# AdaLN block: projection and statistics by halves, feed-forward from slot 9, an end of 12 steps, and Silu there

## The chip, the cores and the metric

The kernel runs on 1 core of one Trainium2 chip. Times are device microseconds of the whole launch. TensorE (PE), VectorE (DVE), ScalarE (ACT), GpSimd (POOL) and SyncE (SP) each run their own instruction list in order and wait for one another on semaphores.

## The reference

The block takes `x` of shape (2, 2048, 256), 32 tiles of 128 tokens, and computes (cut to what matters):

```python
h = _layernorm(x) * (1 + ca) + sa
# attention part: a selective scan over each sequence
u = silu(conv3(layer_norm(h, ln_w, ln_b) @ in_proj_W.T) + conv_b)        # 96 channels
dbc = u @ x_proj_W.T                                                     # delta_r (6), B (16), C (16)
delta = softplus(delta_r @ dt_proj_W.T + dt_proj_b) * 0.001
state[t] = exp(delta * A) * state[t-1] + delta * B * u                   # 16 states per channel
y = sum_n(C * state) + u * D_param
x = x + ga * (y @ out_proj_W.T + h)
# feed-forward part
h = _layernorm(x) * (1 + cb) + sb
logits = h @ router_w.T;  e = argmax(logits);  s = sigmoid(max(logits))  # 8 experts, top 1
gate, up = split((h * s) @ gate_up_proj[e]);  routed = (up * silu(gate)) @ down_proj[e]
shared = silu(h @ shared_gate_w) * (h @ shared_up_w) @ shared_down_w
return x + gb * (shared + routed)
```

## The kernel before, in words

**Stages.** After a preparation (about 70 us) come four walks of 24 slots each, one per chunk of 512 tokens of both sequences (8 tiles: tiles 0 to 3 of the first sequence, 4 to 7 of the second). A slot is one scan tile: TensorE spreads B over 128 rows (L1614), DVE multiplies in PSUM (L1221) and scans (L1228, a third scan buffer allows POOL to lag by two), POOL multiplies by C (L595), TensorE sums the states (L1623), ACT makes the decays (L848) and keeps the last state (L854). After the walks come numbered end steps for the rest of the shared feed-forward, with the routing of tokens to experts from step 8 on, and then the routed phase of 39 tiles (`step5`), which starts when the row numbers are known and the first rows are gathered.

**What else lies in a walk.** In walk c: the preparation of chunk c+1 (convolution L1566, projections L1576 and L1579, softplus on ACT and DVE), the splitting of expert weights on ACT and POOL (L926, L632), the output projection of chunk c-1 and its addition to `x` on DVE (L1237) with statistics (L1240), and the shared feed-forward of chunk c-1, one tile every three slots. All of it is put in slots by tables of numbers at the top of the file. `FIRST` is the slot in which the first tile of the feed-forward enters; its later parts follow 2 to 8 slots behind. POOL prepares the tile's input (L601, L602) two slots ahead, ACT normalises it (L865) two before that.

**Order.** Every engine walks through the same slots in its own list. So TensorE's broadcast for slot j+2 is the first thing of its slot j, and it waits for DVE's scan of slot j; what TensorE has behind it in that slot comes before the next broadcast. Nothing of a later slot passes a waiting instruction of an earlier one. In the end steps TensorE does for each step the gate and up products of one tile (12 bf16 matmuls of 512 columns, L1680 to L1682), the router (L1692), the transposes (L1666, L1687) and the down product (12 of 256 columns) of tiles one and two steps older. Before, `FIRST_END` is 19 (the first tile that enters after the walks), so 13 tiles are left; the last two end steps are interleaved with the first two routed ones.

**The activation.** `silu(g)*u` is made from a tanh there: ACT writes tanh(g/2) (L984), DVE computes (tanh+1)*u (L1469) and times g (L1470); the down weights carry a factor 0.5.

## Time and profile before

| | |
|---|---|
| median of 3 runs | 711.65 us (711.33 to 716.96) |
| the profiled execution | 713.52 us, its span 711.7 us, mean granted TensorE clock 0.951 |
| busy, share of the span | PE 84%, DVE 77%, ACT 47%, POOL 62% |
| walks 0, 1, 2, 3 | 69.92, 168.29, 252.78, 343.03, to the last scan at 423.86 us |
| end steps up to the routing | to 481.34 us |
| routing, with the last end steps | to the first gather of routed rows at 517.22 us |
| routed phase | to 711.7 us |

The stretches are read as follows: a walk goes from its first scan to the first scan of the next; the last ends with the start of the last scan. "The routing" begins with the first instruction of `one_hot` on DVE (L1341). A row of the profile gives start, duration, engine, line, operation, output and inputs, and in brackets the idle time before it with what ended it. A mean granted clock of 0.5 is TensorE's lower level, 1.0 its upper.

### The profile page before, as it was taken

To read this page: it belongs to the slowest core of one execution; us is meant where nothing else is said; L and a number is where in the kernel's file an instruction comes from. 1 tells how busy PE (TensorE), PEld (TensorE's weight loads), DVE (VectorE), ACT (ScalarE), POOL (GpSimd) and SP (SyncE) were. 2 spreads that over 40 slices of the span, in tenths; PEclk is the share of its full clock that TensorE was granted. 3 is DMA by queue.
4 is the path that set the end of the run, shared out by engine and by line. 5 is a ranking of instruction groups with operands and counts; after the bars stand their busy time and mean duration, and the time that the engine had idled before them with its cause. 6 is when DMAs were issued, how large, how long until landed. Compare 5 with 4: busy or idle time off the path is not lost.

```text
span 711.7 us, 11111 instructions
## 1 busy us (share of the span) xinstructions
PE 594.8 (84%) x3232; PEld 350.2 (49%) x3232; DVE 545.0 (77%) x1075; ACT 337.1 (47%) x706; POOL 441.7 (62%) x444
## 2 busy tenths in 40 slices
PE   4766767877867889988888799799679999999993
PEld 1442444343332345544455456575456666666662
DVE  4878998898878698889998987568846666666663
ACT  0358456688446665568554463453133333333330
POOL 1166786567998689987776782520077766666622
PEclk9899789999987999999999999999899999999998
DMA  7802222324656456454955559913043232222310
GB/s 220 227 1 83 77 80 60 105 77 127 210 167 185 138 159 186 141 172 153 308 176 166 181 171 381 419 54 129 30 118 101 88 88 86 72 85 89 85 32 9
DMA packets 58188, 96.75 MB, mean 136 GB/s; under 512 B 12008, under 2 KB 29683, under 8 KB 57012
## 3 DMA queue, kind: packets, MB, share of 16 engines
q1 hardware_dynamic: 49300, 80.27, 35.3%
q0 software_dynamic: 5616, 14.43, 7.1%
q10 hardware_dynamic: 3216, 1.35, 0.8%
q8 instruction: 30, 0.49, 0.3%
q14 instruction: 26, 0.21, 0.1%
HBM read 70.58 MB, written 26.35 MB: 136 GB/s over the span
## 4 chain that ended last, share of the span: by engine, by line
PE 52%; DVE 22%; issue 11%; ACT 7%; POOL 5%; DMA 2%; SPq 0%; DVEq 0%; POOLq 0%; ACTq 0%
PE PS L1680 9%; PE PS L1681 9%; PE PS L1682 9%; PE PS L1623 5%; DVE WR L1228 5%; DVE PS L1221 4%; PE PS L1687 3%; POOL WR L595 2%; PE PS L1666 2%; PE PS L1524 2%; PE PS L1558 2%; PE PS L1576 2%; PE PS L1566 1%; PE PS L1614 1%; DVE av L1272 1%
## 5 line engine op out<-in xcount | busy, mean ns | idle before, releaser
L595 POOL TENSOR_TENSOR WR<-WR 128x512 f32<-128x512 f32 x96 | 126.6, 1321 | 44.6 <-DVE WR L1228 41.7
L1228 DVE TENSOR_TENSOR_SCAN WR<-WR,PS 128x512 f32<-128x512 f32 x96 | 122.9, 1280 | 12.4 <-issue 5.9
L1623 PE MATMUL PS<-WR,CST 128*128 128x512 f32 x192 | 107.8, 644 | 5.1 <-POOL WR L595 3.0
L848 ACT ACTIVATE WR<-H,WR 128x512 f32<-128x512 f32 x96 | 68.7, 716 | 28.8 <-DVE WR L1228 28.6
L1614 PE MATMUL PS<-WR 96*128 96x512 bf16 x96 | 38.8, 405 | 50.3 <-DVE WR L1228 48.8
L649 POOL DMA_INDIRECT H<-xs,idin x39 | 39.1, 1003 | 60.6 <-DVEq L1406 49.0
L1496 DVE TENSOR_TENSOR av<-sg,PS 128x512 f32<-128x512 f32 x39 | 26.8, 688 | 65.1 <-ACT sg L1014 65.1
L666 POOL DMA_INDIRECT out<-yb,idout x39 | 39.6, 1015 | 50.0 <-DVE yb L1510 31.5
L1221 DVE TENSOR_TENSOR PS<-H,PS 128x512 f32<-128x512 f32 x96 | 65.7, 684 | 1.2 <-PE PS L1614 1.1
L1014 ACT ACTIVATE sg<-PS 128x512 f32<-128x512 f32 x39 | 23.3, 597 | 86.0 <-PE PS L1682 86.0
L1680 PE MATMUL PS<-WR,hT 128*128 x156 | 59.1, 379 | 0.7 <-issue 0.7
L1681 PE MATMUL PS<-WR,hT 128*128 x156 | 59.1, 379 | 0.0
L1682 PE MATMUL PS<-WR,hT 128*128 x156 | 59.1, 379 | 0.0
L1614 PEld LDWEIGHTS PS<-WR 96*128 96x128 bf16 x96 | 9.5, 99 | 77.6 <-DVE WR L1228 62.9
L1687 PE MATMUL PS<-CST,av 128*128 128x128 f32 x284 | 43.8, 278 | 4.0 <-DVE aT L1476 3.7
L1623 PEld LDWEIGHTS PS<-WR,CST 128*128 128x128 f32 x192 | 38.5, 205 | 16.2 <-POOL WR L595 7.2
L656 POOL DMA_INDIRECT H<-xr,idin x39 | 38.2, 979 | 11.9 <-issue 11.3
L1687 PEld LDWEIGHTS PS<-CST,av 128*128 128x128 f32 x284 | 35.5, 143 | 16.8 <-DVE av L1470 4.6
L1680 PE MATMUL PS<-WR,aT 128*128 x156 | 42.5, 273 | 1.1 <-DVE yb L1507 1.1
L1681 PE MATMUL PS<-WR,aT 128*128 x156 | 42.5, 273 | 0.0
L1682 PE MATMUL PS<-WR,aT 128*128 x156 | 42.5, 273 | 0.0
L1558 PEld LDWEIGHTS PS<-av,WR 128*128 128x128 f32 x192 | 26.1, 211 | 18.3 <-ACT av L744 14.6
(258 smaller groups left out, 1533.8 us busy)
## 6 DMA issues: line engine op xcount, KB each, us to landing
WR<-crows SPq DMA_DIRECT2D x64, 192.0 KB, 3.3
WR<-wsp SPq DMA_DIRECT2D x8, 1536.0 KB, 14.5
...
```

The lines of the kernel that those rows point to most:

```text
L595: nc.gpsimd.tensor_tensor(g[:, k % 2, :], hs[:, k % NH, :], cs[:, k % NCS, :], ALU.mult).then_inc(S["g"], 1)
L666: gp.indirect_dma_start(out=of, out_offset=bass.IndirectOffsetOnAxis(ap=idout[:, t:t + 1], axis=0), in_=yb[:, t % 2, :], in_offset=None, b ...
L848: nc.scalar.activation(dA[:, k % 2, :], dl(c, X), ACT.Exp, scale=Apar[:, i:i + 1]) \
L1221: ch.link(V.tensor_tensor(PS[:, i % 2, :], ww(c, X), PS[:, i % 2, :], ALU.mult))
L1228: V.tensor_tensor_scan(hs[:, k % NH, :], dA[:, k % 2, :], PS[:, i % 2, :], state[:, i:i + 1], ALU.mult, ALU.add).then_inc(S["sc"], 1)
L1558: last = T.matmul(PS[:, 7, X * P:(X + 1) * P], winT[:, m, k, :], zT[:, i % 2, b, k, :], start=(j == 0), stop=(j == n - 1))
L1614: T.matmul(PS[:, i % 2, :], sel[0:SR, i, :], parts(c, SR), start=True, stop=True) \
L1623: T.matmul(PS[:, 3, :], ident, g[:, (c * NTILE + i) % 2, :], start=(i in (0, NA)), stop=(i in (NA - 1, NTILE - 1))).then_inc(S["y"], 1)
L1680: T.matmul(o, lhs[:, 0, k, :], wh(k), start=(k == 0), stop=False)
L1681: T.matmul(o, lhs[:, 0, k, :], wl(k), start=False, stop=False)
L1682: last = T.matmul(o, lhs[:, 1, k, :], wh(k), start=False, stop=(k == n - 1))
L1687: last = T.transpose(PS[:, 6, k * P:(k + 1) * P], av[:, p, k * P:(k + 1) * P], ident)
```

## The change

The tables move work between slots and stages:

- `FIRST` goes from 15 to 9: the feed-forward of a chunk enters six slots (two tiles) earlier. `FIRST_END` becomes 21, so 11 tiles are left for the end instead of 13, and the end steps that stand alone go from 14 to 12 (`JOIN`). The bursts of chunk 3's transposes, and the routing, come two steps earlier.
- The output projection was in slots 1, 4, 7, 10 of the next walk. Pairs 0 and 1 (first sequence) are now made in slots 19 and 22 of the chunk's own walk, pairs 2 and 3 in slots 1 and 4 of the next. For chunk 3, pairs 2 and 3 are in end steps 0 and 1.
- The statistics are closed in two halves (slots 0 and 6, POOL's roots in 1 and 7, the mean terms in 2 and 8) where it was once (12, 12, 13).
- In walk 0 the convolution of chunk 2 moves from slots 19 and 22 to 17 and 20.
- Scaling and storing of finished rows move four slots forward in walks 2 and 3; in the end steps the scaling is in steps 6 and 7.
- In the end steps from 1 on ACT computes Silu, and DVE one product (silu(g)*2)*u.

The core of the diff:

```diff
-FIRST = 15
+FIRST = 9
-PROJ = {1 + 3 * k: k for k in range(U // 2)}
-STATS = 12
+PROJ_OWN, PROJ_NEXT = {19: 0, 22: 1}, {1: 2, 4: 3}
+STATS = (0, 6)
-CONV_NEXT = {0: (19, 22), 1: (17, 20)}
+CONV_NEXT = {0: (17, 20), 1: (17, 20)}
-BURST = {4 + k: 2 * k for k in range(U // 2)}
-JOIN = 14
+BURST = {2 + k: 2 * k for k in range(U // 2)}
+JOIN = 12
...
+            def roots_rows(f, h):
+                gp.wait_ge(S["rv3"], f * 2 + h + 1)
+                own = rs[:, 0, h * TPC:(h + 1) * TPC]
+                nc.gpsimd.tensor_tensor(own, own, expo[:, 0:TPC], ALU.pow).then_inc(S["sq3"], 1)
...
-                    nc.scalar.activation(sg[:, q % 2, :], PS[:, gate_bank(q), :], ACT.Tanh, scale=0.5).then_inc(S["sgs"], 1)
+                    nc.scalar.activation(sg[:, q % 2, :], PS[:, gate_bank(q), :], ACT.Silu if s >= 1 else ACT.Tanh,
+                                         scale=1.0 if s >= 1 else 0.5).then_inc(S["sgs"], 1)
...
-                if s in (6, 7, 8, 9):
-                    for u in range(TPC):
-                        scaled(NC - 2 + (s - 6) // 2, (s - 6) % 2 * TPC + u)
+                if s in (6, 7):
+                    for u in range(U):
+                        scaled(NC - 2 + s - 6, u)
...
+            def aggregate(f, h):
+
+                if f >= 1:
+                    v.wait_ge(S["n3"], f * U - (TPC if h == 0 else 0))
                 ch.wait()
+                for u in range(h * TPC, (h + 1) * TPC):
+                    ch.inc(V.bn_aggr(mv[:, 0, u, :], st[:, u, :]))
...
+            def mean_term(f, h):
+                v.wait_ge(S["sq3"], f * 2 + h + 1)
+                own = slice(h * TPC, (h + 1) * TPC)
+                V.scalar_tensor_tensor(nm[:, 0, own], mv[:, 0, own, 0], -1.0, rs[:, 0, own], ALU.mult, ALU.mult) \
+                    .then_inc(S["nm3"], 1)
...
+            def proj_slot(c, j):
+                if (fk := projected(c, j - 1)) is not None:
+                    proj_add(*fk, 5)
+                if c >= 1 and j in STATS:
+                    aggregate(c - 1, STATS.index(j))
+                if c >= 1 and j - 2 in STATS:
+                    mean_term(c - 1, STATS.index(j - 2))
...
-                if s == 8:
+                if s == 6:
                     one_hot()
...
-                    ch.link(V.scalar_tensor_tensor(av[:, p, :], sg[:, p, :], 1.0, PS[:, gate_bank(q) + 1, :], ALU.add, ALU.mult))
-                    V.tensor_tensor(av[:, p, :], av[:, p, :], PS[:, gate_bank(q), :], ALU.mult).then_inc(S["a"], 1)
+                    if s == 0:
+                        ch.link(V.scalar_tensor_tensor(av[:, p, :], sg[:, p, :], 1.0, PS[:, gate_bank(q) + 1, :], ALU.add, ALU.mult))
+                        V.tensor_tensor(av[:, p, :], av[:, p, :], PS[:, gate_bank(q), :], ALU.mult).then_inc(S["a"], 1)
+                    else:
+                        V.scalar_tensor_tensor(av[:, p, :], sg[:, p, :], 2.0, PS[:, gate_bank(q) + 1, :], ALU.mult, ALU.mult) \
+                            .then_inc(S["a"], 1)
```

Three places show how the instructions stand. The line numbers of the changed file differ a little from those of before.

On ACT in slot 18 of walk 0, from the decay of scan tile 19 to that of tile 20, before (L796, L805 and L801 are abs, exp and relu of the softplus, L736 the normalising of an input unit):

```order
L848 ACTIVATE WR<-H,WR 128x512
L854 ACTIVATE WR<-WR 128x1
L796 ACTIVATE WR<-WR 128x512
L805 ACTIVATE WR<-WR 128x512
L801 ACTIVATE H<-WR 128x512
L736 ACTIVATE sg<-H,nm,rs 128x256 x2
L752 ACTIVATE WR<-PS,WR 128x128 x2
L848 ACTIVATE WR<-H,WR 128x512
```

and now:

```order
L853 ACTIVATE WR<-H,WR 128x512
L859 ACTIVATE WR<-WR 128x1
L768 ACTIVATE WR<-PS,WR 128x512
L801 ACTIVATE WR<-WR 128x512
L810 ACTIVATE WR<-WR 128x512
L806 ACTIVATE H<-WR 128x512
L741 ACTIVATE sg<-H,nm,rs 128x256 x2
L757 ACTIVATE WR<-PS,WR 128x128 x2
L853 ACTIVATE WR<-H,WR 128x512
```

The reading of the convolution from PSUM (L763 before, L768 now) stands ahead of them instead of two slots later.

On POOL in slots 7 to 9 of walk 1 (L540 and L543 gate the residual rows, L549 and L553 split B, L632 splits weights, L595 is the scan tile's product), before:

```order
L543 TENSOR_TENSOR R<-R,tmp 128x256 x2
L549 TENSOR_TENSOR WR<-WR 96x512
L632 TENSOR_TENSOR WR<-WR 128x512
L595 TENSOR_TENSOR WR<-WR 128x512 x2
L553 TENSOR_TENSOR WR<-WR 32x512
```

and now:

```order
L545 TENSOR_TENSOR R<-R,tmp 128x256 x2
L551 TENSOR_TENSOR WR<-WR 96x512
L565 TENSOR_TENSOR rs<-rs,expo 128x4
L608 TENSOR_TENSOR H<-H,MODB 128x256
L609 TENSOR_TENSOR H<-H,MODB 128x256
L638 TENSOR_TENSOR WR<-WR 128x512
L602 TENSOR_TENSOR WR<-WR 128x512 x2
L555 TENSOR_TENSOR WR<-WR 32x512
```

The roots of the second half and the input of the first feed-forward tile stand between two scan tiles' products (L602 now).

On DVE in an end step with a burst, before, from the activation's products on:

```order
L1469 SCALAR_TENSOR_TENSOR av<-sg,PS 128x512
L1470 TENSOR_TENSOR av<-av,PS 128x512
L1430 TENSOR_TENSOR H<-PS,H 128x256 x2
L1476 TENSOR_TENSOR aT<-PS,aT 128x512
L1480 TENSOR_TENSOR R<-R,PS 128x256
```

and now:

```order
L1468 SCALAR_TENSOR_TENSOR av<-sg,PS 128x512
L1431 TENSOR_TENSOR H<-PS,H 128x256 x2
L1475 TENSOR_TENSOR aT<-PS,aT 128x512
L1479 TENSOR_TENSOR R<-R,PS 128x256
L1435 COPY LG<-PS 128x8 x2
```

One product is gone, the rest keeps its order. On ACT the one load of the function table of that part (before at the first routed tile, L1014) now stands ahead of the Silu of end step 1, and no other is added: the two tanh of the scores in step 5 follow without one.

## Rows read from the trace of the kernel before

**Rows 1.** Busy time by stretch (us): walks 0 to 3, end steps, routing, routed phase.

```profile
core 0: us, PE busy (x) PEld busy (x) DVE busy (x) ACT busy (x) POOL busy (x), PEclk, DMA share, GB/s
69.92:168.29 98.37, 73.63 (x288) 41.95 (x289) 89.98 (x166) 63.26 (x136) 67.12 (x65) 0.89 0.29 87
168.29:252.78 84.49, 65.97 (x192) 28.37 (x191) 66.94 (x91) 49.36 (x102) 72.86 (x71) 0.86 0.57 172
252.78:343.03 90.25, 80.77 (x418) 43.63 (x416) 82.04 (x131) 59.33 (x126) 76.78 (x78) 0.98 0.55 167
343.03:423.86 80.83, 69.94 (x398) 40.52 (x396) 74.65 (x120) 43.06 (x102) 58.05 (x56) 1.00 0.63 196
423.86:481.34 57.48, 52.97 (x414) 35.14 (x414) 36.62 (x92) 25.98 (x58) 21.59 (x28) 1.00 0.70 277
481.34:517.22 35.88, 28.39 (x187) 18.47 (x184) 30.55 (x71) 8.16 (x15) 0.00 (x0) 0.90 0.22 74
517.22:711.68 194.46, 179.92 (x1183) 119.29 (x1182) 113.77 (x238) 58.51 (x118) 116.88 (x117) 0.99 0.27 78
```

**Rows 2.** Busy time in the two halves of walk 1.

```profile
168.29:207.98 39.69, 31.69 (x78) 13.80 (x77) 30.86 (x39) 22.80 (x47) 37.88 (x40) 0.87 0.59 174
207.98:252.78 44.80, 34.27 (x115) 14.57 (x114) 36.08 (x52) 26.56 (x55) 34.98 (x32) 0.85 0.54 169
```

**Rows 3.** DVE groups by line: shapes, count, busy us, mean ns, idle before.

```profile
L1272 DVE SCALAR_TENSOR_TENSOR av<-sg,PS 128x512 f32<-128x512 f32 x18 | 12.2, 680 | 0.0
...
L1273 DVE TENSOR_TENSOR av<-av,PS 128x512 f32<-128x512 f32 x18 | 12.4, 686 | 0.6
...
L1282 DVE TENSOR_TENSOR aT<-PS,aT 128x512 bf16<-128x512 f32 x17 | 11.4, 669 | 0.5 <-ACT aT L878 0.5
...
L1286 DVE TENSOR_TENSOR hT<-PS,hT 128x256 bf16<-128x256 f32 x19 | 7.7, 404 | 0.1
...
L1276 DVE TENSOR_TENSOR R<-R,PS 128x256 f32<-128x256 f32 x17 | 6.9, 408 | 0.0
...
L1237 DVE TENSOR_TENSOR R<-R,PS 128x512 f32<-128x512 f32 x12 | 8.2, 685 | 8.4 <-PE PS L1649 7.9 <-PE PS L1646 0.4
...
L1240 DVE BATCH_NORM_STATS2 st<-R 128x6 f32<-128x256 f32 x24 | 9.0, 419 | 0.4
```

**Rows 4.** DVE in order of time, start, us: walks 0 and 1.

```profile
163.16 1.28 DVE L1228 TENSOR_TENSOR_SCAN WR<-WR,PS 128x512 f32<-128x512 f32 x1 [1.28 <-issue]
...
205.87 0.69 DVE L1237 TENSOR_TENSOR R<-R,PS 128x512 f32<-128x512 f32 x1 [4.37 <-PE PS L1649]
```

**Rows 5.** ACT in order of time, start, us: walk 0.

```profile
158.34 0.69 ACT L763 ACTIVATE WR<-PS,WR 128x512 f32<-128x512 f32 x1 [1.35 <-PE PS L1566]
```

**Rows 6.** POOL groups by line.

```profile
L601 POOL TENSOR_TENSOR H<-H,MODB 128x256 f32<-128x256 f32 x32 | 23.7, 741 | 15.1 <-ACT H L865 14.8
...
L602 POOL TENSOR_TENSOR H<-H,MODB 128x256 f32<-128x256 f32 x32 | 23.2, 726 | 2.5
...
L626 POOL TENSOR_TENSOR rs<-rs,expo 128x8 f32<-128x8 f32 x3 | 4.9, 1648 | 0.3
...
L534 POOL TENSOR_TENSOR rs<-rs,expo 128x2 f32<-128x2 f32 x16 | 11.6, 723 | 25.7 <-DVE rs L1081 25.2
```

**Rows 7.** DVE in order of time, end steps 6, 7 and 10.

```profile
468.02 0.69 DVE L1469 SCALAR_TENSOR_TENSOR av<-sg,PS 128x512 f32<-128x512 f32 x1 [1.91 <-PE PS L1682]
...
473.19 0.69 DVE L1469 SCALAR_TENSOR_TENSOR av<-sg,PS 128x512 f32<-128x512 f32 x1 [2.02 <-PE PS L1682]
...
491.68 0.69 DVE L1469 SCALAR_TENSOR_TENSOR av<-sg,PS 128x512 f32<-128x512 f32 x1 [0.21 <-DVE eidi L1365]
```

**Rows 8.** ACT in order of time: end step 2 and first routed tile.

```profile
440.42 0.60 ACT L984 ACTIVATE sg<-PS 128x512 f32<-128x512 f32 x1 [2.64 <-PE PS L1682]
...
522.71 1.28 ACT L1014 ACT_TABLE_LOAD   x1
```

**Rows 9.** DVE, line 1102: duration ns min/median/max.

```profile
L1102 DVE SCALAR_TENSOR_TENSOR WR<-WR x8: 692/1080/1642, 63.0 to 322.4; 128x512 f32<-128x512 f32 x8
```

178 lines of the change are left out of this document (76 added, 102 removed).

## The prediction

> **What bounds the kernel now.** I first cut the span into stages with the table of busy times [rows 1]. In walks 0, 2 and 3 DVE is busy 89.98 of 98.37, 82.04 of 90.25 and 74.65 of 80.83 us: what it gets more to do lengthens them. Walk 1 is another case: DVE 66.94, TensorE 65.97, POOL 72.86 of 84.49 us, nobody near full. The end steps are TensorE's: 52.97 of 57.48 us, at the upper clock throughout. The routing is DVE's: 30.55 of 35.88. The routed phase, 194.46 us with TensorE at 179.92, is touched by nothing here; it starts as soon as the row numbers are there. So the question is one of exchange: two tiles leave a stretch where TensorE sets the pace, and enter walk 1.
>
> Then I cut walk 1 in two [rows 2]. Up to 207.98 POOL is busy 37.88 of 39.69 us, nearly without a gap; after it DVE leads with 36.08 of 44.80, so 8.7 us are open. Single waits show what else holds it: before the last addition of the projection DVE sat idle for 4.37 us, behind TensorE [rows 4], and over all 12 such additions in the walks 8.4 us [rows 3]. The mean clock of walk 1 is 0.86 [rows 1], so part of TensorE's work there ran at the lower level.
>
> **The end.** A step of the end is read from two products of the activation, 468.02 and 473.19 [rows 7]: 5.17 us, in a step that also has a burst (one more group of transposes and one more router). The removed steps have none; I take 4.7 us for one, between that and the 4.1 us (52.97/13) that comes out if TensorE's whole busy time is spread over 13 tiles. Two steps: 9.4 us. Two projection pairs leave the end too. On DVE a pair costs 0.69 + 2 x 0.42, about 1.5 us [rows 3]; on TensorE it is a handful of matmuls, bounded by 0 and that, and I take 0.9. One of these 0.9 comes back, since the pair of slot 22 now stands ahead of the last sum of states, which y waits for: net -0.9. The closing of the statistics in halves lets ACT normalise 4 and 4 tiles instead of 2 and 6, and removes the wait for the roots in step 3; against it, POOL now has the second roots ahead of the input of tile 23, for which TensorE waits in step 2. TensorE is idle for 4.5 us in this stretch [rows 1]; I let it lose 1.0 of them (bounds: 3 less, 2 more).
>
> The Silu: each end step from 1 on saves one DVE operation of 0.69 us [rows 3]. While TensorE leads that buys nothing: the product waited 1.91 and 2.02 us for it [rows 7]. In the routing it counts: at 491.68 the product came right behind the routing's own work, with 0.21 us idle. There are five products in that part, the last of which stands beside the matmuls that sort the rows; four count, 2.8 us. In the step where the routing starts ACT has 8 scalings ahead of the next Silu where it had 4, which takes 0.6 back: -2.2. The end and the routing together: 9.4 + 0.9 + 1.0 + 2.2 = **13.5 us less**.
>
> The load of the table moves from the first routed tile (1.28 us) to the gap ahead of the gate's activation, which is 2.64 us in step 2 [rows 8]: it is hidden in both places, at nothing; without that cover it costs 1.28. The Trainium skill (ScalarE: Activation LUTs, section What ACT_TABLE_LOAD costs) puts a switch at about 2.66 us with the drain that it measures beside the load. By it the switch would fill the whole gap of 2.64 us, and the saving would be between 12.1 and 13.5. The trace here shows the load alone, at 1.28 us.
>
> **Walk 0.** It gets the additions of two pairs, 2 x 1.5 = 3.0 us of DVE, and DVE is 91% busy. What goes: the convolution's reading on ACT, which waited 1.35 us for TensorE and took 0.69 [rows 5], stood ahead of the decay for which the scan at 163.16 waited 1.28 us [rows 4]; I count 2.0 for that and a smaller twin at the start of walk 1. What comes: in slot 18 the same reading now stands ahead of abs, exp and relu, which wait for a convolution that has only just been issued, and behind them the next decay; about 1.4. Sum +2.4 (bounds 0 and 4.5).
>
> **Walk 1.** Two more tiles pass through it. A tile costs DVE 0.68 + 0.69 + 0.67 + 0.40 + 0.41 = 2.85 us [rows 3], POOL 0.74 + 0.73 = 1.47 [rows 6]. In the first half POOL is what it must pass: two inputs (2.9 us) and two roots instead of none. Roots of 8 columns take 1.65, of 2 columns 0.72 [rows 6]; for 4 between them I take 1.05, so 2.1. That makes POOL 5.0 us longer where it has 1.8 idle, +3.2; the projections that leave slots 7 and 10 make no difference then. In the second half DVE gets two tiles (5.3 after the first part of the first), two pairs (3.0) and loses the closing of the statistics (about 1.5): 6.8 us on 8.7 open ones. The lowest is 2 us, if the gaps take most; the highest is all. I take 4.0. Sum +7.2. A check from the side: walk 2 with 8 tiles is only 5.8 us longer than walk 1 with 3 [rows 1], though walk 1 has two convolutions that it lacks; that speaks for less and is the first rival.
>
> **Walks 2 and 3.** The number of tiles and pairs stays. POOL's two roots of 1.05 for one of 1.65, and the second mean term, give +0.8 in walk 2, where POOL is busy 76.78 of 90.25, and +0.3 in walk 3. The scalings only change slots. A mean term reads two SBUF operands; such an operation on DVE took between 0.69 and 1.64 us beside POOL [rows 9]. The Trainium skill (SBUF — State Buffer, section SBUF: two separate sides) says that such a DVE instruction and a GpSimd instruction that reads SBUF exclude each other for a whole instruction. The spread of that row agrees. By the rule each of the three added mean terms would wait for up to a whole POOL operation, so the walks could come to +15.7 instead of +10.7.
>
> **The sum.** 2.4 + 7.2 + 0.8 + 0.3 = +10.7 us in the walks, -13.5 behind them: -2.8. The profiled execution of 713.52 us (1.8 of it outside its span) becomes 710.7; the median of the three runs is 1.9 lower than it, and I forecast for it 711.65 - 2.8 = **708.9 us**.
>
> **The rivals.**
> *The walk swallows its tiles (chance 0.28).* The 17.5 us that DVE has open in walk 1 take the tiles, TensorE stays busier there and at the upper clock, and the lumps behind the projections (4.37 us) dissolve since the pairs lie where nothing else competes for their bank. For: walk 2 against walk 1; a clock of 0.86. Against: POOL in the first half. Two tiles at (90.25 - 84.49)/5 = 1.15 us give +2.3 in walk 1, walk 0 as above, walks 2 and 3 nearly nothing: +5.2, so 711.65 + 5.2 - 13.5 = 703.4 us.
> *POOL becomes the bound of walks 1 and 2: slower (0.10).* In slot 7 POOL now has gating, the splitting of B, the roots and a tile's input between two scan products. DVE can be two scans ahead of POOL, no more; from the point where this queue is longer than two slots of DVE (about 2 x 1.9 us), each added POOL instruction stands in full: 5.0 in the first half of walk 1 and 7.0 behind it, 2 x (1.05 + 1.47) = 5.0 in walk 2. With walk 0 and 3 that is 19.7, against 13.5: 717.9 us.
> *The mean terms and additions collide with POOL (0.07).* DVE operations with two SBUF operands double beside POOL's, as in rows 9; three mean terms give 3 x (1.64 - 0.69) = 2.9 more than in my sum: 711.8 us. The Trainium skill's rule of SBUF — State Buffer, told above, is this case.
> *The Silu buys nothing (0.05).* If the sorting is held by TensorE or by the stored rows rather than by DVE, 2.2 us stay: 711.1 us.
> The forecast itself has 0.50, with a range of its own of 704.5 to 713.
>
> **How the numbers follow.** A measurement of this kernel can tell about 1%, 7.1 us, from no change: faster is below 704.5, slower above 718.8. Of the first rival three quarters lie below 704.5 (0.21), of the forecast a sixth (0.09): faster 0.30. Of the second rival under half lies above 718.8, with some of what I left out: slower 0.08. Between them 0.62. The range is 700 to 717: it takes in the first rival down to a gain of 12, the bounds of walk 1 and the third and fourth case, and leaves out the upper half of the second.
>
> **What would show it.** In the profile after: the first `one_hot` should come some 2 x 4.7 + 1.9 us earlier behind the last scan (46 instead of 57.5 us), and the routing take about 33.7 instead of 35.9 us; the end steps' DVE groups should have 11 fewer second products, and one table load of 1.28 us ahead of end step 1 with no wait behind it. Walk 1 should be about 92 us; at 87 the first rival is right, at 96 with POOL over 85% busy the second. Walk 0 about 101, with an idle time on DVE before the scan of slot 20. Idle time before the projection's additions (8.4 us) should fall. I am wrong in the forecast, whatever the total, if walk 2 changes by over 2 us, as nothing in it gets more work, or if the routed phase moves from 194.5 us.

## The result, and the profile after

Against the kernel before, in runs on the same chip, the changed kernel took 720.33 us in the median of 10 runs (719.34 to 723.14), the kernel before 713.52 (711.33 to 717.36): a ratio of 1.0103 with a 95% interval of 1.0081 to 1.0125. It is slower, by 7.3 us, about the 1% that was set as the bound. The forecast of 708.9 is missed, and so is its range of 700 to 717. The profiled execution took 723.14 us, its span is 721.3.

The table of busy times by stretch, with the columns of [rows 1] and the same seven stretches (walks 0 to 3, end steps, routing, routed phase):

```profile
core 0: us, PE busy (x) PEld busy (x) DVE busy (x) ACT busy (x) POOL busy (x), PEclk, DMA share, GB/s
67.75:174.73 106.98, 81.02 (x300) 47.16 (x300) 92.20 (x172) 64.69 (x139) 66.92 (x65) 0.86 0.26 81
174.73:271.96 97.23, 78.13 (x270) 36.24 (x271) 72.30 (x105) 52.56 (x109) 75.61 (x75) 0.84 0.49 153
271.96:368.66 96.70, 81.36 (x418) 43.34 (x417) 85.07 (x132) 59.86 (x126) 76.97 (x78) 0.98 0.57 178
368.66:450.22 81.56, 69.82 (x387) 40.05 (x386) 75.09 (x119) 43.31 (x102) 58.96 (x57) 0.98 0.60 187
450.22:493.99 43.77, 41.19 (x330) 27.75 (x330) 26.01 (x74) 19.16 (x41) 18.47 (x24) 1.00 0.71 295
493.99:526.10 32.11, 25.91 (x191) 16.92 (x188) 27.14 (x66) 11.65 (x25) 0.02 (x1) 1.00 0.33 116
526.10:721.30 195.20, 181.50 (x1183) 120.19 (x1182) 113.63 (x238) 57.16 (x117) 116.83 (x117) 0.98 0.28 78
```

Behind the last scan the change gave more than forecast: the end steps are 13.7 us shorter and the routing 3.8, 17.5 together against 13.5. The walks took far more: +8.6, +12.7, +6.5 and +0.7, 28.5 us against 10.7. In walk 1 the length rose by 12.74 us and TensorE's busy time by 12.16 (65.97 to 78.13), so its idle time is what it was: 18.5 and 19.1 us. DVE got 5.4 us more there, POOL 2.8. In walk 2 the added work is another: DVE has 3.0 us more, TensorE 0.6.

One part of walk 0 is not the change's. Slot 11 has the same instructions in both kernels, and so has all that stands ahead of it. It took 4.32 us before and 5.98 after. The slot ahead of it, same view, first the kernel before and then the changed one:

```profile
111.00:115.54 4.54, 4.54 (x21) 2.75 (x20) 4.47 (x12) 1.43 (x3) 2.48 (x3) 1.00 0.71 204
```

```profile
108.83:113.37 4.54, 4.54 (x17) 3.32 (x16) 4.47 (x11) 1.44 (x3) 2.48 (x3) 0.62 0.65 207
```

TensorE worked for the whole slot in both, at a granted clock of 1.00 and of 0.62, and came out late in the second. Slots 16 and 17 look alike (1.00 and 0.63; slot 17 took 4.52 and 5.80 us). Slot 17 now has a convolution in it, but this isn't the cause: E8 and E15 below leave walk 0 of the kernel before as it is, and have 5.98 us in slot 11 (E8) and 5.80 and 5.82 in slot 17 (both). So two single profiles can differ by 3 us this way. Slot 5 of walk 1 took 4.62 us in E6 and 6.31 in E10, and slot 22 of walk 2 4.55 in E6 and 6.23 in the changed kernel, with the same instructions up to there in each pair. Slot 5 is not chance alone: it is long in six of the seven kernels that close in halves with the addition on DVE, and 4.62 or 4.63 in the seven others with the projection by halves, which have one closing or the addition on POOL. That leaves 5.6 us of walk 0 to the change, in slots 19 to 23 (16.5 to 22.1 us). Verdicts on a whole kernel go by the ratios.

Three lines of DVE in the trace of after, by line: the constant's addition to the variances, the mean term and the projection's addition; minimum, median and maximum of their lengths, or busy and idle time:

```profile
L1205 DVE TENSOR_SCALAR rs<-mv x8: 170/1071/1084, 176.3 to 463.7; 128x4 f32<-128x4 f32 x8
```

```profile
L1211 DVE SCALAR_TENSOR_TENSOR nm<-mv,rs x8: 146/654/1121, 187.1 to 466.2; 128x4 f32<-128x4 f32 x8
```

```profile
L1237 DVE TENSOR_TENSOR R<-R,PS 128x512 f32<-128x512 f32 x16 | 10.9, 684 | 10.8 <-PE PS L1648 8.0 <-PE PS L1645 2.6
```

A closing of half a chunk makes its slot 3.3 us long instead of 1.9 (slots 0 and 6 of walks 1 to 3; slot 0 of walk 1 had 2.6), and the idle time ahead of the projection's additions did not fall. The 8.4 us of [rows 3] stood ahead of the 12 in the walks; the 10.8 here stand ahead of all 16, and 9.4 of them in the walks, where there are now 14. In walk 1 two waits stand out, DVE in order of time:

```profile
209.22 0.68 DVE L1211 SCALAR_TENSOR_TENSOR nm<-mv,rs 128x4 f32<-128x4 f32 x1 [4.35 <-POOL rs L565]
...
229.07 0.17 DVE L1267 COPY LG<-PS 128x8 f32<-128x8 f32 x1 [6.61 <-PE PS L1696]
```

The longer one is for the router of the first feed-forward tile, in slot 13, and is taken up below. For the wait of 4.35 us, POOL's own queue shows why the roots came late: in slot 7 they stand behind the gating (L542, L545) and the splitting of B (L551).

```profile
204.28 1.40 POOL L542 TENSOR_TENSOR tmp<-H,WR 128x256 f32<-128x256 f32 x2
205.64 1.41 POOL L545 TENSOR_TENSOR R<-R,tmp 128x256 f32<-128x256 f32 x2
207.12 1.09 POOL L551 TENSOR_TENSOR WR<-WR 96x512 f32<-96x512 f32 x1
208.17 1.01 POOL L565 TENSOR_TENSOR rs<-rs,expo 128x4 f32<-128x4 f32 x1
```

In walk 0 ScalarE has the wait that was foreseen at 1.4 us, but it is 3.80 us long, and DVE's 2.14 behind it:

```profile
154.03 0.69 ACT L768 ACTIVATE WR<-PS,WR 128x512 f32<-128x512 f32 x1 [3.80 <-PE PS L1565]
```

```profile
156.00 0.80 DVE L1100 TENSOR_SCALAR WR<-WR 128x512 f32<-128x512 f32 x1 [2.14 <-ACT WR L810]
```

### The profile page after: what moved, and what is told of

The parts are those of the page before. It is cut to its first block, busy times and chain, and to the rows that moved or that the text cites. A ratio compares the mean times of both kernels' runs of the same rounds, so it can differ in the third digit from the quotient of the medians.

```text
span 721.3 us, 11120 instructions
## 1 busy us (share of the span) xinstructions
PE 600.0 (83%) x3232; PEld 353.7 (49%) x3232; DVE 541.9 (75%) x1072; ACT 337.9 (47%) x706; POOL 442.2 (61%) x448
## 4 chain that ended last, share of the span: by engine, by line
PE 53%; DVE 20%; ACT 8%; issue 8%; POOL 7%; DMA 2%; SPq 0%; DVEq 0%; POOLq 0%; ACTq 0%
PE PS L1684 9%; PE PS L1686 9%; PE PS L1685 9%; PE PS L1622 5%; DVE WR L1231 5%; DVE PS L1224 3%; PE PS L1691 3%; PE PS L1557 3%; POOL WR L602 2%; PE PS L1565 2%; PE PS L1670 2%; PE PS L1613 2%; PE PS L1523 1%; PE PS L1575 1%; ACT WR L853 1%
## 5 line engine op out<-in xcount | busy, mean ns | idle before, releaser
L602 POOL TENSOR_TENSOR WR<-WR 128x512 f32<-128x512 f32 x96 | 124.6, 1299 | 70.4 <-DVE WR L1231 57.9
L1622 PE MATMUL PS<-WR,CST 128*128 128x512 f32 x192 | 110.2, 657 | 4.8 <-POOL WR L602 3.0
L1557 PEld LDWEIGHTS PS<-av,WR 128*128 128x128 f32 x192 | 27.8, 223 | 16.1 <-ACT av L749 12.5
```

The lines of the kernel that those rows point to most:

```text
L602: nc.gpsimd.tensor_tensor(g[:, k % 2, :], hs[:, k % NH, :], cs[:, k % NCS, :], ALU.mult).then_inc(S["g"], 1)
L1557: last = T.matmul(PS[:, 7, X * P:(X + 1) * P], winT[:, m, k, :], zT[:, i % 2, b, k, :], start=(j == 0), stop=(j == n - 1))
L1622: T.matmul(PS[:, 3, :], ident, g[:, (c * NTILE + i) % 2, :], start=(i in (0, NA)), stop=(i in (NA - 1, NTILE - 1))).then_inc(S["y"], 1)
```

## The experiments

Ratios are to the kernel before, runs on the same chip, with 95% intervals; 0.01 is 7.1 us. Lengths of the walks, the end steps and the routing are from one profiled execution each, cut at the same instructions as above.

| kernel | ratio | walk 0 | 1 | 2 | 3 | end | routing |
|---|---|---|---|---|---|---|---|
| before | 1 | 98.4 | 84.5 | 90.2 | 80.8 | 57.5 | 35.9 |
| changed | 1.0103 (1.0081-1.0125) | 107.0 | 97.2 | 96.7 | 81.6 | 43.8 | 32.1 |
| E1 halves only | 1.0164 (1.0135-1.0194) | 104.2 | 88.2 | 97.2 | 80.5 | 54.5 | 34.2 |
| E2 convolution later | 1.0078 (1.0041-1.0115) | 106.6 | 97.1 | 96.4 | 80.7 | 43.8 | 32.1 |
| E3 closing in slot 5 | 1.0102 (1.0064-1.0139) | 104.1 | 96.5 | 97.0 | 81.4 | 43.8 | 32.2 |
| E4 Silu undone | 1.0158 (1.0129-1.0187) | 106.9 | 97.2 | 96.7 | 80.7 | 44.9 | 34.2 |
| E5 one closing | 1.0049 (1.0023-1.0076) | 104.0 | 81.5 | 94.2 | 79.2 | 55.4 | 34.2 |
| E6 changed, POOL light in walk 1 | 1.0027 (1.0005-1.0050) | 105.6 | 91.4 | 96.4 | 81.6 | 43.8 | 32.1 |
| E7 changed, addition on POOL | 1.0014 (0.9985-1.0043) | 106.7 | 91.8 | 96.5 | 79.0 | 43.9 | 33.7 |
| E8 before, Silu, addition on POOL | 0.9926 (0.9896-0.9955) | 101.4 | 81.7 | 88.8 | 81.0 | 55.8 | 32.1 |
| E9 before, POOL light | 0.9976 (0.9947-1.0006) | 98.6 | 80.5 | 90.1 | 80.8 | 57.5 | 35.7 |
| E10 changed, POOL light | 1.0048 (1.0019-1.0077) | 104.2 | 93.0 | 97.1 | 80.7 | 43.8 | 32.1 |
| E11 E7, pieces moved | 0.9984 (0.9961-1.0008) | 103.9 | 90.5 | 95.8 | 79.0 | 43.9 | 33.6 |
| E12 E8, pieces moved | 0.9924 (0.9893-0.9956) | 99.9 | 80.0 | 90.8 | 83.4 | 55.8 | 32.1 |
| E13 E7, mean term later | 1.0020 (0.9995-1.0045) | 104.1 | 94.1 | 95.9 | 78.5 | 43.9 | 32.1 |
| E14 one tile, one closing, Silu | 0.9971 (0.9945-0.9997) | 104.2 | 86.4 | 93.0 | 79.7 | 49.0 | 32.1 |
| E15 before, Silu | 0.9932 (0.9906-0.9958) | 99.8 | 83.8 | 90.2 | 80.8 | 55.6 | 32.1 |
| E16 E8, pieces moved in walk 1 | 0.9890 (0.9859-0.9920) | 98.4 | 80.7 | 90.5 | 81.0 | 55.8 | 32.1 |
| E17 E5, pairs of walk 0 at 17, 21 | 0.9972 (0.9953-0.9990) | 101.6 | 80.4 | 93.6 | 79.2 | 55.4 | 34.2 |
| E18 E17 with Silu and E16's edits | 0.9895 (0.9868-0.9922) | 102.6 | 79.6 | 94.1 | 79.4 | 53.8 | 32.2 |

**E1, the halves alone.** The projection's tables of the changed kernel in a kernel with the tiles and the activation of before. The second closing is in slot 9, not in 6:

```diff
-PROJ = {1 + 3 * k: k for k in range(U // 2)}
-STATS = 12
+PROJ_OWN, PROJ_NEXT = {19: 0, 22: 1}, {1: 2, 4: 3}
+STATS = (0, 9)
-CONV_NEXT = {0: (19, 22), 1: (17, 20)}
+CONV_NEXT = {0: (17, 20), 1: (17, 20)}
```

> The kernel before with the projection and the statistics by halves alone: the feed-forward still begins in slot 15, the end has 14 steps and the activation is Tanh with two products. The second half's statistics close in slot 9 instead of 6, since the rows of the earlier chunk are still being normalised until slot 8. Theory A (the time that the walks lost beyond my sum comes from waits that the new places of projection, convolution and statistics bring): walk 0 about 107 us as in the changed kernel, walks 1 and 2 together 4 to 8 us longer than before, the end 1 to 2 us shorter; in all 11 to 16 us slower than before. Theory B (the walks lost it to the two tiles that were moved into them): walk 0 at most 101 us, walks 1 and 2 less than 2 us longer, in all +1 to +4 us.

Measured: 11.7 us slower than before, within what theory A said for the whole and far from B. Its parts were less well placed: walk 0 took 104.2 us and not 107 (the 3 us of slots 11 and 17), walks 1 and 2 are 10.6 us longer and not 4 to 8, and the end is 3.0 us shorter and not 1 to 2. Walk 2 alone has 6.9 us, as in the changed kernel, though no tile was moved. It is slower than the changed kernel by 4.3: the halves are what costs, and something in the rest pays; E4 tells what.

**E2, the convolution of walk 0 a slot later**, `CONV_NEXT[0] = (18, 21)`.

> The changed kernel with the two convolutions of walk 0 one slot later (18 and 21 instead of 17 and 20), so that ScalarE's reading of their result in slots 19 and 22 no longer stands ahead of the softplus of slot 18 as soon as they are issued. Theory A: the 3.80 us that ScalarE waits there, with the 2.14 us that DVE then waits, go; walk 0 3 to 5 us shorter than the 107.0 us of the changed kernel, and the whole 3 to 5 us faster than it. Theory B (walk 0 is simply full, with two more additions on an engine 91% busy): under 1 us.

Measured: 1.8 us less than the changed kernel by the ratios, with intervals that overlap. Slot 19 is back at 4.9 us, but slot 23 is 6.9: its addition now waits 2.89 us for TensorE, which has convolution and pair one behind the other. Walk 0 is 0.4 us shorter by the profiles: the wait moved.

**E3, the second closing a slot earlier**, `STATS = (0, 5)`.

> The changed kernel with the second half's statistics closed in slot 5 instead of 6: its roots then stand on POOL in slot 6, ahead of the gating of slot 7, and the mean term on DVE in slot 7. Theory A: the 4.35 us that DVE waits for the roots in slot 8 of walk 1, and the 2.1 us in walk 2, go; the whole 4 to 6 us faster than the changed kernel. Theory C (POOL is what walks 1 and 2 are made of, and the wait only shows it): the same POOL work stands in the queue, DVE waits for it at the next scan product instead, and under 1.5 us comes back.

Measured: no change (1.0102, known to about 3 us), where theory A had 4 to 6 us. The wait for the roots fell to 0.46 us, and DVE waited 2.05 us at a scan and 1.54 for ScalarE behind it: slots 5 to 12 of walk 1 went from 27.4 to 27.0 us. Theory A on this wait falls.

**E4, the Silu undone** (Tanh and two products in all end steps).

> The changed kernel with Tanh and two products in all end steps, as before: only the Silu is undone. My sum put it at 2.2 us, all of it in the routing. The end and the routing came out 4.0 us better than that sum. Theory D (the Silu bought more than the four products of the routing, since the shorter way from gate to transposes also stops TensorE's idling in the end steps): 4 to 6 us slower than the changed kernel. Theory E (the sum was right on the Silu, and the steps' own length was mis-sized): 2 to 3 us slower.

Measured: 1.0158, 3.9 us slower than the changed kernel; by the profiles 1.1 us in the end steps and 2.1 in the routing. Between the two theories, nearer to D: more than the 2.2 of the sum, and 1.1 us of it in the end steps, where the sum had nothing. Beside E1 it shows what the two tiles are worth: 1.0158 against 1.0164, nothing within the uncertainty of some 3 us (the second closing is in slot 9 in E1 and in 6 here, so it isn't the tiles alone). They save 9.6 us in the end (54.5 to 44.9) and cost 9.0 in walk 1 (88.2 to 97.2). The row of walk 1 in E1, then in E4:

```profile
172.76:260.98 88.22, 69.01 (x195) 29.58 (x195) 69.70 (x94) 48.68 (x101) 73.43 (x71) 0.83 0.55 168
```

```profile
174.43:271.64 97.21, 78.04 (x271) 36.18 (x272) 72.34 (x106) 52.67 (x109) 75.61 (x75) 0.84 0.49 152
```

The length grew by 8.99 us, TensorE's busy time by 9.03, DVE's by 2.6, POOL's by 2.2.

**E5, one closing.** E1 with the statistics closed once, over eight tiles, in slot 12.

> As the kernel of halves alone (E1), but the statistics of a chunk close once, in slot 12 (in the end in step 3), as before: only the projection stands in two halves. Against the kernel before, E1 lost 5.9, 3.7 and 6.9 us in walks 0, 1 and 2. Theory A1 (the second closing is what costs in walks 1 and 2: a second root, an addition of the constant that takes 1.07 us beside POOL, a second mean term): walk 0 stays at about 104 us, walks 1 and 2 come back to within 1.5 us of before, so the kernel is about 6 to 8 us faster than E1, and 3 to 5 us slower than before. Theory A2 (the projection's new slots cost, since the pairs of 19 and 22 fall on slots in which the convolution and the step's own work already fill DVE and TensorE): walks 1 and 2 stay within 2 us of E1, and in all at most 4 us come back.

Measured: 8.2 us faster than E1 (1.0049 against 1.0164), theory A1's size and no longer A2's. Walk 1 gave back 6.7 us, walk 2 3.0, walk 3 1.2. Neither walk came to within 1.5 us of before, as A1 had it: walk 1 is 3.0 us shorter than before (81.5 against 84.5), and in walk 2 4.0 us stay with the projection's new slots, so A2 holds for that remainder. The row of its walk 1, under E1's above, has 3.9 us less of busy TensorE for the same 195 matmuls, and 1.2 of DVE:

```profile
172.05:253.56 81.51, 65.07 (x195) 27.59 (x195) 68.47 (x91) 48.47 (x101) 73.15 (x70) 0.85 0.60 182
```

**E6, E9 and E10, a light POOL.** The subtraction that splits a piece of the weights, some 1.1 us each, on one column: 14 of the 16 in walk 1, and in E9 and E10 also all 16 in walk 2 (E6 has `c == 1` where these have `c in (1, 2)`). These kernels leave the low parts of the weights out.

```diff
-                    nc.gpsimd.tensor_tensor(lo, raw[:, k % 2, :], hi, ALU.subtract).then_inc(S["wlo"], 1)
+                    m = 1 if c in (1, 2) and k >= SHARED + 2 else raw.shape[-1]
+                    nc.gpsimd.tensor_tensor(lo[:, 0:m], raw[:, k % 2, 0:m], hi[:, 0:m], ALU.subtract).then_inc(S["wlo"], 1)
```

> The changed kernel with POOL's splitting of the weights (1.08 us an operation) cut to one column in walk 1, but for the first two pieces: some 12 us of POOL's 75.6 us there are gone, nothing else; the low parts of these weights are left out of the result. Theory P (POOL is what walk 1 with two more tiles runs into, above all in slot 13, where it was busy 10.90 of 11.67 us): walk 1 is 5 to 10 us shorter than the 97.2 us of the changed kernel. Theory Q (the tiles cost their matmuls at the lower clock and DVE's operations, and POOL only keeps pace): walk 1 changes by less than 3 us.

> The kernel before with POOL's splitting of the weights cut to one column in walks 1 and 2 (but for the first two pieces, whose low parts alone stay right); it is one corner of a square whose others are the kernel before, the changed kernel and E10. Theory R (each walk has a stretch, slots 4 to 13, which POOL paces, and one, slots 14 to 23 and 0 to 3, which DVE paces; the change took two additions of the projection out of the first, where they cost nothing, and put them in the second, where they are paid): here the first stretch of walk 2, 41.2 us before, gets 2 to 5 us shorter and the second stays. Theory S (DVE paces both): walk 2 changes by under 1.5 us.

> The changed kernel with the same cut in walks 1 and 2 (the same low parts left out). Walk 1 as in E6, about 91.4 us. Theory R: slots 4 to 13 of walk 2, 40.0 us in the changed kernel, get 3 to 6 us shorter, and the gap between changed and before in walk 2, 6.5 us, shrinks to 3 to 5 us when both have a light POOL, since the pairs are then paid in both. Theory S: walk 2 stays at 96.5 us within 1.5, and the gap with it.

E6 alone read like theory P: walk 1 5.9 us shorter. The square corrects it. In E6 slot 5 happened to have its short form (4.62 us against 6.26 and, in E10, 6.31); without that a light POOL gives 4.2 us in walk 1 of the changed kernel (97.2 to 93.0) and 4.0 in the kernel before (84.5 to 80.5). The gap between the two is 12.7 us with POOL's whole work and 12.6 without a sixth of it. The rows of walk 1, E9, then E10; POOL has 59.86 and 62.76 us of work in them, TensorE 63.24 and 75.30:

```profile
166.57:247.05 80.48, 63.24 (x192) 26.79 (x191) 67.26 (x92) 49.26 (x102) 59.86 (x71) 0.89 0.61 186
```

```profile
172.63:265.66 93.03, 75.30 (x270) 35.37 (x271) 73.66 (x105) 52.45 (x109) 62.76 (x75) 0.87 0.53 161
```

By these profiles POOL does pace a part of walk 1, but it did so before, and it is not why the change is slower. The ratios leave more room: a light POOL is worth 1.7 us in the kernel before (E9) and 3.9 in the changed one (E10), so the gap goes from 7.3 to 5.1 us, and the difference of 2.2 is within an uncertainty of some 3. In walk 2 a light POOL changes nothing in either kernel (90.2 to 90.1, 96.7 to 97.1): theory R is wrong there. S has the right numbers, which doesn't show that DVE is the cause.

**E7, the constant's addition on POOL**, ahead of its roots:

```diff
-                ch.wait()
-                V.tensor_scalar(rs[:, 0, half], mv[:, 0, half, 1], EPS, None, ALU.add).then_inc(S["rv3"], 1)
+                ch.link(nc.gpsimd.tensor_scalar(rs[:, 0, own], mv[:, 0, own, 1], EPS, None, ALU.add))
```

> The changed kernel with the addition of the constant to the variances moved from DVE (1.07 us each in the walks) to POOL, ahead of its roots: six such operations leave DVE in walks 1 to 3. If DVE's time is what each closing costs, the walks get 4 to 6 us shorter in all, most of it in walks 2 and 3, where DVE is 88% busy, and the rest of it is eaten in walk 1 where POOL is the longer queue. If it only waits there for POOL anyway (the same operation took 0.17 us in the end), under 2 us.

Measured: 1.0014, 6.3 us faster than the changed kernel, and no slower than the kernel before. The slots of a closing are 2.2 us instead of 3.3. By the profiles walk 1 gave 5.4 us (1.6 of them in slot 5's short form), walk 3 2.5 and walk 2 only 0.2, so the size was forecast and the places were not. (The changed kernel's walk 3 of 81.6 us is on the long side: E4, with the same instructions in it, took 80.7.)

**E8 and E15, the kernel before with Silu**, with and without that addition on POOL:

```diff
+                    nc.scalar.activation(sg[:, q % 2, :], PS[:, gate_bank(q), :], ACT.Silu if s >= 1 else ACT.Tanh, ...)
-                    ch.link(V.scalar_tensor_tensor(av[:, p, :], sg[:, p, :], 1.0, PS[:, gate_bank(q) + 1, :], ALU.add, ALU.mult))
-                    V.tensor_tensor(av[:, p, :], av[:, p, :], PS[:, gate_bank(q), :], ALU.mult).then_inc(S["a"], 1)
+                    V.scalar_tensor_tensor(av[:, p, :], sg[:, p, :], 2.0, PS[:, gate_bank(q) + 1, :], ALU.mult, ALU.mult)
```

> The kernel before with two edits: Silu with one product in the end steps from 1 on, and the addition to the variances moved to POOL. Projection, statistics and feed-forward stand as before. The Silu came out at 3.25 us between two profiled runs (1.1 in the end, 2.1 in the routing); the addition is three of 1.03 us in the walks. Together 4 to 6 us faster than the kernel before, if the Silu is worth there what it was worth behind the changed walks; 2 us faster if the end of 14 steps hides it.

> The kernel before with Silu and one product in the end steps from 1 on, nothing else. If the Silu is worth there what E4 measured in the changed kernel (3.3 us between profiled runs, 4.1 between medians): 3 to 4.5 us faster than before, and E8's addition on POOL was worth the other 1 to 2 of its 5.3. If it buys only what the sum said: 2.2 us.

Measured: the Silu alone 0.9932, 4.8 us faster; with the addition 0.9926. The Silu is the one part of the change that pays by itself. The routing fell from 35.9 to 32.1 us. Its row, beside that of [rows 1]:

```profile
479.18:511.24 32.06, 25.77 (x189) 16.93 (x188) 27.09 (x66) 8.70 (x17) 0.00 (x0) 1.00 0.24 83
```

DVE has 3.46 us less in it: five products of 0.69, where the sum counted four and took 0.6 off. The granted clock there is 1.00 against 0.90, with 2.6 us less of busy TensorE for the same work. The clock isn't what shortened it: E8's routing took 32.1 us at 0.95, with TensorE busy for 27.4 us. What the addition on POOL is worth in this kernel (0.4 us by the ratios, 3.5 in walks 1 and 2 by the profiles) is within the uncertainty; why it is so much less than in E7 is told below.

**E11, E12 and E16, the pieces moved.** In walks 1 and 2 (E16: in walk 1 alone) the splitting of the weights leaves slots 4, 7, 10 and 13 for 14, 17, 20 and 23:

```diff
+PIECE_SLOTS = (0, 1, 3, 6, 9, 12, 14, 15, 16, 17, 18, 19, 20, 21, 22, 23)
+            if c in (1, 2):
+                return SHARED + (c - 1) * 2 * U + PIECE_SLOTS.index(j) if j in PIECE_SLOTS else None
```

> The changed kernel with the addition on POOL (E7), and in walks 1 and 2 the splitting of the weights (ScalarE's copy, POOL's subtraction and the transfers) moved out of slots 4, 7, 10 and 13 into 14, 17, 20 and 23; the same amount of work. Theory R: four subtractions of 1.08 us leave the stretch that POOL paces, walks 1 and 2 get 3 to 4 us shorter each, in all 6 to 8 us faster than E7 and so faster than the kernel before by 5 or more. Theory T (what counts is one late input, not POOL's sum; ten pieces one behind the other make ScalarE wait for their transfers and stand ahead of its softplus): within 2 us of E7 or slower.

> The kernel before with Silu, the addition on POOL (both as E8) and the same move of the splitting of the weights. Theory R: 2 to 3 us off each of walks 1 and 2 (81.7 and 88.8 us in E8), the whole near 702 us. Theory T: as E8, or up to 3 us slower.

> E8 with the splitting of the weights moved out of slots 4, 7, 10 and 13 in walk 1 alone. E12 had walk 1 at 80.0 us against 81.7 in E8, and lost 2.0 in walk 2 and 2.4 in walk 3. Expected: walk 1 at 80, walk 2 between 89 and 91, walk 3 as in E8, in all 0 to 2 us faster than E8.

Measured: E11 is 2.1 us under E7 (0.9984 against 1.0014), E12 0.1 us under E8, and E16 2.6 under E8, none more than its uncertainty. The 6 to 8 us of theory R are not there, nor its 702 us for E12 (709.4), as E10 says too. E16 is the fastest kernel of the study with 0.9890: 705.6 us against 713.2 in its own runs.

**E13, the second mean term later**: on DVE in slot 12 instead of 8, in E7.

> E7 (the changed kernel with the addition on POOL) with the second half's mean term in slot 12 of DVE instead of slot 8; it is wanted by ScalarE in slot 17 only. The wait for the second roots in slot 8 (5.00 us in E7's walk 1, 2.70 in walk 2) cannot occur there any more. Theory C (POOL's queue is what slots 5 to 13 of walk 1 are made of; DVE may be three scans ahead of it and no more): DVE waits for the products of the scan instead, and walk 1 is within 1.5 us of the 91.8 us of E7. Theory A (the wait itself costs, as TensorE stands behind it): 4 to 7 us faster than E7.

Measured: 1.0020, as E7, with walk 1 at 94.1 us (91.8 in E7). DVE in order of time, where the 4.35 us (5.00 in E7) had been:

```profile
204.10 1.28 DVE L1229 TENSOR_TENSOR_SCAN WR<-WR,PS 128x512 f32<-128x512 f32 x1 [2.54 <-issue]
...
208.01 1.28 DVE L1229 TENSOR_TENSOR_SCAN WR<-WR,PS 128x512 f32<-128x512 f32 x1 [2.05 <-issue]
...
210.84 0.42 DVE L1285 TENSOR_TENSOR hT<-PS,hT 128x256 bf16<-128x256 f32 x1 [1.54 <-ACT hT L887]
```

The wait for the second roots, the second longest of DVE in the changed kernel's walk 1, costs nothing by itself. Its place is taken at once by 2.54, 2.05 and 1.54 us further on.

**E14, one tile and one closing**: FIRST = 12, an end of 13 steps, the statistics closed in slot 6, Silu, addition on POOL. In this kernel the first tile of the end takes its activation from other banks of PSUM than its gate and up products are in, so that tile's values are not the reference's; number and kinds of the instructions are as they would be.

> Projection by halves, but the feed-forward from slot 12 (one tile more in walk 1 instead of two, an end of 13 steps), the statistics closed once, in slot 6, with Silu in the end and the addition on POOL. E5 (projection by halves, one closing in slot 12, no tile moved) was 3.5 us slower than before; Silu takes some 4 us, the addition 1 to 2, and one tile should be near zero if two are (E4 against E1: 0.4 us less). So 1 to 3 us faster than before. If the tile costs less in walk 1 than the 4.8 us that it saves in the end, because POOL's queue is not over its limit with one, then 4 to 7 us faster.

Measured: 0.9971, 2.1 us faster than before, as expected. Against E5, which closes in slot 12 and has the addition on DVE, walk 1 is 4.9 us longer, and its TensorE 4.9 us busier:

```profile
172.66:259.11 86.45, 69.94 (x230) 30.92 (x234) 68.27 (x97) 50.39 (x105) 73.71 (x73) 0.88 0.56 171
```

The end is 6.5 us shorter than E5's, of which the Silu has 1.1 (E4) to 1.8 (E15). One tile is about as neutral as two.

**E17, the pairs of walk 0 elsewhere**: E5 with

```diff
+PROJ_FIRST = {17: 0, 21: 1}
-CONV_NEXT = {0: (17, 20), 1: (17, 20)}
+CONV_NEXT = {0: (19, 22), 1: (17, 20)}
```

> E5 (projection by halves, one closing) with walk 0 alone changed: the convolution back in slots 19 and 22, the pairs in 17 and 21, so that the convolution's reading stands on ScalarE as it did in the kernel before. E5's walk 0 was 104.0 us, 98.4 before. If the place costs (ScalarE's reading ahead of the softplus of slot 18, TensorE with convolution and pair one behind the other): walk 0 at 101 to 102 us, the 2.9 us of two additions and no more, and the kernel 2 to 3 us faster than E5. If TensorE is what slots 18 to 23 of walk 0 are made of, wherever the pairs stand: within 1 us of E5's walk 0.

Measured: 0.9972, 5.5 us faster than E5, where 2 to 3 were expected; by the ratios it is 3 us at least, and what gave the rest isn't shown (walks 1 and 2 are 1.1 and 0.6 us shorter with the same instructions). Walk 0 took 101.6 us against 104.0, in the range expected. Walk 0 in E5, then in E17: the same busy times within 0.9 us, 2.4 us less of length.

```profile
68.07:172.05 103.98, 78.27 (x300) 44.76 (x300) 92.17 (x171) 64.71 (x139) 66.89 (x65) 0.88 0.26 83
```

```profile
67.88:169.43 101.55, 78.00 (x300) 44.87 (x300) 93.02 (x172) 64.21 (x138) 67.20 (x65) 0.88 0.28 85
```

**E18, what is left together.**

> E17 (projection by halves with the pairs of walk 0 in 17 and 21, one closing, no tile moved; 0.9972 of before) with Silu in the end, the addition on POOL, and the splitting of the weights moved in walk 1 as in E16. The Silu measured 4.0 and 4.8 us in E4 and E15, the addition under 1, the move about 2.5. If they add up: 7 us under E17, 0.987 of before or 704 us, just under E16. If the Silu's gain in the routing and that of the halves are the same gain (routing 32.1 us in the changed kernel and in E15 alike): 2 us less, 0.990.

Measured: 0.9895, the second of the two expectations, though the interval takes in both; the lengths of the routing speak for it: the gain of the halves in the routing (35.9 to 34.2 us) and the Silu's (to 32.1) are the same gain. E18 and E16 are level, at about 705.6 us: the halves, rid of what they cost, are worth nothing beyond the Silu.

## Why the prediction was wrong

**The split of the miss.** The sum said -2.8 us, the ratio says +7.3: 10 us. By the ratios the projection's halves with one closing cost 3.5 us (E5), the second closing 8.2 (E1 against E5), the two tiles -0.4 (E4 against E1) and the Silu -3.9 (changed against E4). In the sum the same parts stood at: halves and closings together 1.6 (2.4 in walk 0, 1.1 in walks 2 and 3, less 1.9 in the end), tiles -2.2 (7.2 in walk 1, roots and pairs there included, less 9.4 in the end), Silu -2.2. Divided by the work that was counted in it, some 2.2 us of walk 1's 7.2 are the halves' (an estimate): 3.8 against 11.7 measured (E1) for them, -4.4 against -0.4 for the tiles. So the larger part of the miss lies with the halves and a smaller one with the tiles, and the Silu gives 1.7 back. The step that failed first is the price of closing the statistics twice: 1.1 us in walks 2 and 3 and a share of walk 1's 7.2, where 8.2 were measured. In walk 1 a second one failed, the price of a tile.

**Walk 1, +7.2 against +12.7: TensorE was left out of the price of a tile.** Of the 12.7 us 3.7 came with the halves (E1; by E5 and E1, 6.7 for the second closing less 3.0 that the projection's new slots gave) and 9.0 with the tiles. I added up what a tile costs DVE (2.85 us) and POOL (1.47) and set it against the open time of each, and had walk 1's TensorE before me with 65.97 of 84.49 us, "nobody near full". TensorE's own price, 4.1 us a tile in the same prediction's reading of the end, was left out. E1 against E4 shows 9.0 us of length for 9.0 us of TensorE, and E14 4.9 for 4.9. TensorE's idle time in walk 1 is 14.9 to 20.4 us in all twenty kernels, with 190 matmul records or 271: the matmuls of a tile put into its queue did not fill these gaps. The reading of it is that TensorE waits there in its own order for scans and products. The wait of 6.61 us in slot 13 shows one case, first TensorE's row with its own wait and then one of the tile's six matmuls of the same length:

```profile
224.69 1.17 PE L1622 MATMUL PS<-WR,CST 128*128 128x512 f32 x2 [2.09 <-POOL WR L602]
...
226.07 0.63 PE L1684 MATMUL PS<-WSh,hT 128*128 128x512 bf16 x1
```

TensorE waits 2.09 us for POOL's product, then the tile's matmuls pass one behind the other, 0.63 us each at the lower level (0.38 at the upper, as at 219.20 us in the same trace), and DVE waits for the router behind them. The clock does not make the exchange a loss: E4 has 9.0 us more of busy TensorE in walk 1 than E1 for 76 more records, and 9.5 us less in the end steps and the routing together for 76 fewer. The changed kernel's walk 1 in four stretches (slots 0 to 3, 4 to 12, 13, 16) has a mean clock of 0.78 and 0.71 in the first two, and in slot 16 TensorE busy for the whole 7.92 us:

```profile
174.73:190.23 15.50, 10.47 (x23) 4.86 (x24) 13.32 (x20) 9.68 (x18) 12.17 (x12) 0.78 0.44 131
190.23:219.53 29.30, 21.92 (x44) 8.63 (x43) 20.77 (x28) 14.18 (x33) 26.69 (x30) 0.71 0.51 158
219.53:231.20 11.67, 8.57 (x32) 3.46 (x29) 4.96 (x7) 5.14 (x12) 10.90 (x12) 0.85 0.56 173
...
235.34:243.26 7.92, 7.92 (x45) 4.22 (x43) 4.04 (x7) 6.03 (x14) 4.61 (x5) 0.97 0.30 90
```

So the exchange of two tiles for two end steps is even, and the first rival, by which the walk swallows them, fell for the same reason.

**The closing by halves, +0.8 and +0.3 against 8.2 us in three walks.** I counted the roots and a mean term, and not the addition of the constant, which I had only inside the closing's 1.5 us. It takes 0.17 us by itself and 1.07 or 1.08 in all six places in the walks, 6.4 us together; in the kernel before its three took 2.65 us. Two rows of the changed kernel show what it does in that time:

```profile
176.09 1.27 POOL L602 TENSOR_TENSOR WR<-WR 128x512 f32<-128x512 f32 x1
...
176.31 1.07 DVE L1205 TENSOR_SCALAR rs<-mv 128x4 f32<-128x4 f32 x1
```

POOL's product began 0.22 us earlier and ends at 177.36, the addition at 177.38. It is so in all six: each began 0.22 or 0.23 us behind a POOL product and ended 0.02 to 0.04 us behind it. The two in the end, with POOL idle, took 0.17. The mean terms do the same, as in walk 2:

```profile
285.02 1.26 POOL L602 TENSOR_TENSOR WR<-WR 128x512 f32<-128x512 f32 x1
285.18 1.12 DVE L1211 SCALAR_TENSOR_TENSOR nm<-mv,rs 128x4 f32<-128x4 f32 x1
```

Six of them took 4.03 us in the walks, the three of the kernel before 0.69. That is 3.3 us more, about the 2.9 at which the third rival priced it, at a chance of 0.07; how much of it is lost time no run shows. The Trainium skill (SBUF — State Buffer, section SBUF: two separate sides) has the pair of ports that the two engines share as an exclusive lock for a whole instruction, and names among those who take it DVE's operations in a mode with two ports, besides those with two SBUF inputs. The trace agrees for the mean terms, which have two: five of the six end 0.01 to 0.02 us behind a POOL instruction. The additions have one, and whether they run in such a mode no run shows.

Taking the addition off DVE gave back 6.3 us (E7): six lengths of 6.4 us went, and the mean terms stayed at 3.9. In the kernel before the same edit gave 0.4 us (E8 against E15), and the mean terms say why. DVE, the mean term, E15 and then E8:

```profile
L1209 DVE SCALAR_TENSOR_TENSOR nm<-mv,rs x4: 152/271/677, 215.3 to 449.6; 128x8 f32<-128x8 f32 x4
```

```profile
L1209 DVE SCALAR_TENSOR_TENSOR nm<-mv,rs x4: 678/1050/1056, 213.3 to 446.8; 128x8 f32<-128x8 f32 x4
```

Three additions, 3.1 us together, went there, and the three mean terms in the walks grew from 0.7 to 3.2: they now meet POOL. The rest of the second closing's price is not settled. Between E5 and E1 additions and mean terms have 3.6 us more, of 8.2. Walk 1 has 3.9 us more of busy TensorE for the same count of matmuls, at a mean clock of 0.83 against 0.85; 1.7 of it is slot 5's long form, and what in the closing brings the lower level on isn't shown.

**Walk 0, +2.4 against +5.6 (and 3.0 in slots 11 and 17).** The additions are as costed, and the wait behind the convolution's reading was named; it was sized at 1.4 us and is 3.80 on ScalarE, 2.14 on DVE, and two further waits for TensorE stand before the additions (1.49 and 1.12 us). What the convolution's old place had cost was overrated: it was counted as 2.0 us of gain. E2 moved the waits, E17 took them away: +3.2 us against before, the two additions and little more.

**Walk 2, +0.8 against +6.5.** The prediction called itself wrong if this moved by more than 2 us. "The number of pairs stays" was the error: they left slots 7 and 10 for 19 and 22, and their additions went from slots 8 and 11 to 20 and 23. The stretch of slots 4 to 13, before and after:

```profile
267.10:308.73 41.63, 38.94 (x201) 21.87 (x200) 36.86 (x63) 23.24 (x52) 38.24 (x41) 0.98 0.56 166
```

```profile
289.18:329.17 39.99, 35.55 (x192) 19.39 (x190) 34.34 (x56) 22.57 (x52) 37.02 (x40) 1.00 0.49 150
```

DVE has 2.5 us less to do there and the stretch is 1.6 us shorter. Slots 19, 20, 22 and 23 are 5.6 us longer (1.7 of it slot 22's long form), and slots 0 to 3, with the first closing, add 2.9. That POOL holds it there was my theory (R) and fell with E10; that TensorE does is likely (it is busy for the whole of slots 4, 7, 13, 16, 19 and 22) but wasn't tested.

**The end, -13.5 against -17.5.** Two steps: 9.4 forecast, 9.6 measured (E1 to E4). The pairs and TensorE's idle time: 1.9 forecast, 2.9 measured in the end steps of E1. The Silu: 2.2 forecast in the routing alone, 2.1 there and 1.1 in the end measured; the end steps' products had been called free because TensorE leads, yet TensorE's transposes wait for each of them, so a shorter one probably brings the next forward. In the routing E1 and E4 have 34.2 us, the kernel before 35.9 at a clock of 0.90: 1.7 us that no step had. The table load cost nothing, as forecast: it ran from 459.95 to 461.23 us, and the Silu behind it began at 462.58, after another 1.34 us of waiting for TensorE. The routed phase moved by 0.7 us.

**The rivals.** The one of the other side had the right sign and with 717.9 us nearly the time, and its mechanism is not the one: by the profiles POOL paces walk 1 in both kernels alike, and walk 2, where that rival had 5.0 us, in neither (E9, E10). The third had the mechanism of the mean terms, and the additions beside POOL are the same case, which it didn't price.
